# A second norm with a negated mean, z's high part on GpSimd, and a new order of all queues

### Which function is being tuned?

```python
# x, ctx: (16, 128, 256); W1: (1024, 256); W2: (256, 1024), ternary signs times powers of two
x = x + wkv(time_decay, time_first, k=layernorm(x), v=ctx)      # a recurrence over the 128 steps
h = einsum('bsd,fd->bsf', layernorm(x), W1)
a = gelu(clip(round(h / 0.1), -32768, 32767) * 0.1)
out = x + einsum('bsf,df->bsd', a, W2)
# layernorm: (x - mean) / sqrt(var + 1e-5)
```

### Which lines change?

The mean of norm 2 is negated in a small GpSimd operation, as that of norm 1 is already, and z is (x + (-mean)) * root where it was (x - mean) * root. The fp16 high part zT_hi is made by GpSimd from the fp32 zT in SBUF; ScalarE makes one copy of PSUM per group instead of two. VectorE's z_low waits for GpSimd instead of ScalarE. The lists of GpSimd, ScalarE, VectorE and TensorE have a new order.

```diff
-        nmean = sb("nmean", [P, NB])
+        nmean = sb("nmean", [P, 2, NB])
...
-            def variance_of(k, g, st):
+            def moments_of(k, g, st):
                 b = batches(g)
                 PL.tensor_scalar(ve[:, k, b], st[:, b, 2], 1.0 / C, EPS, ALU.mult, ALU.add).then_inc(moments[k], 1)
-            def root_of(k, g):
-                b = batches(g)
+                PL.tensor_scalar(nmean[:, k, b], st[:, b, 1], -1.0, 1.0, ALU.mult, ALU.mult).then_inc(moments[k], 1)
+                pool.wait_ge(moments[k], 2 * (g + 1))
                 PL.tensor_tensor(root[:, k, b], ve[:, k, b], minus_half[:], ALU.pow).then_inc(rooted[k], 1)
...
             def norm2(g):
...
-                    last = PL.tensor_scalar(z[g % 2][:, i, :], xs[:, b, :], st2[:, b, 1:2], root[:, 1, b:b + 1],
-                                            ALU.subtract, ALU.mult)
+                    last = PL.tensor_scalar(z[g % 2][:, i, :], xs[:, b, :], nmean[:, 1, b:b + 1],
+                                            root[:, 1, b:b + 1], ALU.add, ALU.mult)
                 last.then_inc(z_ready, 1)
+
+            def z_high(g):
+                pool.wait_ge(zT_ready, g + 1)
+                PL.tensor_scalar(zT_hi[g % 2][:], zT[g % 2][:], 1.0, 1.0, ALU.mult, ALU.mult).then_inc(zT_hi_ready, 1)
...
             def copy_z(g):
                 a.wait_ge(z_turned, g + 1)
                 if g >= 2:
                     a.wait_ge(h_ready, K * (g - 1))
-                if g >= WHOLE:
-                    S.activation(zT_hi[g % 2][:], ps_z[:], ACT.Copy, scale=Z_SCALE)
                 S.activation(zT[g % 2][:], ps_z[:], ACT.Copy, scale=Z_SCALE).then_inc(zT_ready, 1)
...
             def z_low(g):
-                v.wait_ge(zT_ready, g + 1)
+                v.wait_ge(zT_hi_ready, g - WHOLE + 1)
                 V.scalar_tensor_tensor(out=zT_lo[g % 2][:], in0=ps_z[:], scalar=Z_SCALE, in1=zT_hi[g % 2][:],
                                        op0=ALU.mult, op1=ALU.subtract).then_inc(zT_lo_ready, 1)
```

More of the change, by code:

```diff
@@ L147, in build_wkv_ffn @@
         zT_ready = sem("zT_ready")
+        zT_hi_ready = sem("zT_hi_ready")
         zT_lo_ready = sem("zT_lo_ready")
@@ L263, in norm1 @@
                 pool.wait_ge(stats1, g + 1)
[L264 to L267, removed]
+                moments_of(0, g, st1)
                 pool.wait_ge(rooted[0], g + 1)
-                PL.tensor_tensor(nmr1[:, b], nmean[:, b], root[:, 0, b], ALU.mult).then_inc(nmr1_ready, 1)
+                PL.tensor_tensor(nmr1[:, b], nmean[:, 0, b], root[:, 0, b], ALU.mult).then_inc(nmr1_ready, 1)
             def times_v(g):
@@ L278, in roots2 @@
                 pool.wait_ge(stats2, g + 1)
-                variance_of(1, g, st2)
-                pool.wait_ge(moments[1], g + 1)
-                root_of(1, g)
+                moments_of(1, g, st2)
             def norm2(g):
@@ L306, in _ @@
             times_v(2)
+            norm1(4)
+            norm1(5)
             times_v(3)
-            norm1(4)
+            times_v(4)
             roots2(0)
             norm2(0)
-            norm1(5)
-            times_v(4)
+            times_v(5)
             norm1(6)
+            norm1(7)
             roots2(1)
-            times_v(5)
             norm2(1)
-            norm1(7)
             times_v(6)
+            z_high(1)
             roots2(2)
             norm2(2)
+            times_v(7)
+            z_high(2)
             high_part(4)
@@ L324, in _ @@
             high_part(6)
+            norm2(3)
+            roots2(4)
+            z_high(3)
+            norm2(4)
             high_part(7)
[L326 to L329, removed]
             high_part(8)
             high_part(9)
+            z_high(4)
             high_part(10)
+            roots2(5)
+            norm2(5)
             high_part(11)
             high_part(12)
-            roots2(5)
             high_part(13)
-            norm2(5)
+            z_high(5)
+            roots2(6)
             high_part(14)
+            norm2(6)
             high_part(15)
             high_part(16)
-            roots2(6)
-            norm2(6)
             high_part(17)
             high_part(18)
+            z_high(6)
             high_part(19)
@@ L347, in _ @@
             high_part(21)
+            roots2(7)
             high_part(22)
+            norm2(7)
             high_part(23)
-            roots2(7)
-            norm2(7)
+            z_high(7)
             high_part(24)
@@ L439, in _ @@
             to_exp()
+            exp_k(0)
             coefficients()
-            exp_k(0)
             exp_k(1)
+            log_den(0, 0)
+            reciprocal(0, 0)
             exp_k(2)
-            log_den(0, 0)
             look_at_weights(0)
             log_den(0, 1)
-            reciprocal(0, 0)
             reciprocal(0, 1)
             look_at_weights(1)
+            weights(0)
             log_den(1, 0)
-            weights(0)
             exp_k(3)
+            reciprocal(1, 0)
+            exp_k(4)
+            weights(1)
+            weights(2)
             look_at_weights(2)
+            weights(3)
+            log_den(1, 1)
+            weights(4)
+            log_den(2, 0)
             look_at_weights(3)
[L455 to L459, removed]
             reciprocal(1, 1)
-            log_den(2, 0)
-            weights(4)
+            exp_k(5)
             copy_z(0)
+            log_den(2, 1)
             reciprocal(2, 0)
-            exp_k(4)
             weights(5)
-            log_den(2, 1)
-            quantise(0)
+            log_den(3, 0)
             weights(6)
@@ L471, in _ @@
             weights(7)
-            exp_k(5)
+            quantise(0)
+            exp_k(6)
             quantise(1)
+            reciprocal(3, 0)
             to_gelu()
             gelu(0)
-            quantise(2)
             gelu(1)
-            gelu(2)
             to_exp()
[L480 to L483, removed]
+            exp_k(7)
             log_den(3, 1)
             log_den(4, 0)
+            copy_z(1)
+            quantise(2)
             reciprocal(3, 1)
+            log_den(4, 1)
+            quantise(3)
             reciprocal(4, 0)
-            copy_z(1)
-            log_den(4, 1)
+            log_den(5, 0)
             reciprocal(4, 1)
             to_gelu()
+            gelu(2)
+            copy_z(2)
             gelu(3)
             quantise(4)
+            gelu(4)
             quantise(5)
-            gelu(4)
             gelu(5)
             quantise(6)
-            copy_z(2)
             gelu(6)
@@ L502, in _ @@
             to_exp()
-            exp_k(7)
-            log_den(5, 0)
+            reciprocal(5, 0)
+            log_den(5, 1)
             quantise(8)
-            reciprocal(5, 0)
+            log_den(6, 0)
+            reciprocal(5, 1)
+            copy_z(3)
             quantise(9)
[L508 to L511, removed]
             reciprocal(6, 0)
@@ L514, in _ @@
             log_den(6, 1)
-            quantise(11)
             reciprocal(6, 1)
@@ L518, in _ @@
             gelu(8)
+            quantise(11)
+            copy_z(4)
             gelu(9)
             quantise(12)
+            gelu(10)
+            gelu(11)
             quantise(13)
-            gelu(10)
-            copy_z(4)
-            gelu(11)
+            quantise(14)
             gelu(12)
-            quantise(14)
+            quantise(15)
             gelu(13)
             gelu(14)
-            quantise(15)
             quantise(16)
             gelu(15)
+            copy_z(5)
+            gelu(16)
             quantise(17)
-            gelu(16)
-            copy_z(5)
             quantise(18)
             gelu(17)
-            quantise(19)
-            gelu(18)
             to_exp()
             log_den(7, 0)
-            quantise(20)
+            quantise(19)
             reciprocal(7, 0)
             log_den(7, 1)
+            reciprocal(7, 1)
+            quantise(20)
+            to_gelu()
+            gelu(18)
+            gelu(19)
             quantise(21)
-            reciprocal(7, 1)
             copy_z(6)
-            to_gelu()
-            gelu(19)
             quantise(22)
             gelu(20)
-            quantise(23)
             gelu(21)
             gelu(22)
-            gelu(23)
+            quantise(23)
             quantise(24)
             quantise(25)
+            gelu(23)
+            gelu(24)
+            copy_z(7)
+            gelu(25)
             quantise(26)
-            gelu(24)
-            gelu(25)
-            copy_z(7)
             quantise(27)
             gelu(26)
+            quantise(28)
             gelu(27)
-            quantise(28)
             gelu(28)
@@ L674, in _ @@
             statistics1(0)
+            statistics1(1)
             signs()
-            statistics1(1)
+            statistics1(2)
             decay_rows()
-            statistics1(2)
             statistics1(3)
@@ L686, in _ @@
             combine(1, 0)
+            scan(1, 1)
             products(0)
-            scan(1, 1)
```

(156 more changed lines are left out.)

### What does the profiler show before the change?

How to read it: one execution, slowest core, us unless ns; L and a number is a source line. 1 busy time by engine, 2 the same in 40 slices (tenths; PEclk the granted TensorE clock), 3 DMA queues, 4 the chain that set the end, 5 groups by cost and what they waited for, 6 DMA issues and landing times.

```text
span 115.7 us, 1982 instructions
## 1 busy us (share of the span) xinstructions
PE 88.8 (77%) x675; PEld 75.1 (65%) x675; DVE 91.0 (79%) x140; ACT 83.1 (72%) x155; POOL 78.8 (68%) x110
## 2 busy tenths in 40 slices
PE   0025672573999997899791899999999996799980
PEld 0013551453888896788590789888888884788850
DVE  0357799999989999999989925995999891574641
ACT  4233869893999999989989429766999935386700
POOL 4358840979945989958999803898990889747210
PEclk9999999999999999999999599999999999999998
DMA  3799999100000000000000020002002020041022
GB/s 81 249 330 362 365 387 347 56 0 0 3 6 0 3 3 0 0 0 6 0 0 0 0 91 0 6 0 91 0 6 91 5 89 0 0 139 48 0 96 96
DMA packets 7859, 8.54 MB, mean 74 GB/s; under 512 B 420, under 2 KB 7592, under 8 KB 7848
## 3 DMA queue, kind: packets, MB, share of 16 engines
q1 hardware_dynamic: 7840, 8.39, 21.8%
q10 hardware_dynamic: 8, 0.00, 0.0%
HBM read 6.29 MB, written 2.10 MB: 73 GB/s over the span
## 4 chain that ended last, share of the span: by engine, by line
PE 33%; DVE 22%; POOL 18%; issue 10%; DMA 8%; SPq 4%; POOLq 1%; ACT 1%
PE ps_h L868 15%; PE ps_o L893 14%; POOL z L289 9%; DMA xs<-in_x 8%; DVE state L617 7%; POOL act_hi L297 6%; DVE numden L626 3%; DVE st L579 3%; PE ps_z L843 2%; DVE quot L636 2%; DVE y_neg L644 2%; DVE xs L651 2%; SPq L214 2%; SPq L211 2%; PE ps_y L831 2%
## 5 line engine op out<-in xcount | busy, mean ns | idle before, releaser
L297 POOL TENSOR_SCALAR act_hi<-act 128x512 f16<-128x512 f32 x28 | 22.4, 799 | 14.5 <-ACT act L435 13.0
L868 PE MATMUL ps_h<-zT_hi,w1T 128*128 128x256 f16 x112 | 26.4, 276 | 0.7 <-DVE zT_lo L659 0.7
L893 PE MATMUL ps_o<-w2T,act_hi 128*128 128x256 bf16 x112 | 26.6, 275 | 0.1
L893 PE MATMUL ps_o<-w2T,act_lo 128*128 128x256 bf16 x112 | 26.6, 275 | 0.0
L868 PE MATMUL ps_h<-zT_lo,w1T 128*128 128x256 f16 x112 | 26.3, 276 | 0.0
L428 ACT ACTIVATE hq<-ps_h 128x512 int16<-128x512 f32 x32 | 18.9, 592 | 10.2 <-PE ps_h L868 9.9
L664 DVE SCALAR_TENSOR_TENSOR act_lo<-act,act_hi 128x512 f16<-128x512 f32 x28 | 19.9, 715 | 7.9 <-POOL act_hi L297 7.9
L289 POOL TENSOR_SCALAR z<-xs,st,root 128x256 f32<-128x256 f32 x16 | 22.7, 1426 | 0.7
L617 DVE TENSOR_TENSOR_SCAN state<-decay_row,ps_wkv 128x512 f32<-128x512 f32 x16 | 19.4, 1210 | 0.0
L435 ACT ACTIVATE act<-hq 128x512 f32<-128x512 int16 x32 | 19.2, 629 | 0.2
L579 DVE BATCH_NORM_STATS2 st<-xs 128x6 f32<-128x512 f32 x16 | 11.2, 698 | 7.4 <-DMA xs<-in_x 7.4
(11 more groups left out here) (61 smaller groups left out, 155.5 us busy)
## 6 DMA issues: line engine op xcount, KB each, us to landing
xs<-in_x SPq DMA_DIRECT2D x8, 256.0 KB, 7.5
ev_nat<-in_ctx SPq DMA_DIRECT2D x8, 256.0 KB, 6.6
w_nat<-in_L_ffn_W SPq DMA_DIRECT2D x2, 1024.0 KB, 8.8
out_dram<-xs SPq DMA_DIRECT2D x8, 256.0 KB, 2.1
par_rows<-in_L_xattn_time_decay ACTq DMA_DIRECT2D x1, 1.0 KB
par_rows<-in_L_xattn_time_first ACTq DMA_DIRECT2D x1, 1.0 KB
```

What stands on the lines that cost most here:

```text
L297: PL.tensor_scalar(act_hi[:, m % A_BUF, :], act[:, m % A_BUF, :], A_SCALE, 1.0, ALU.mult, ALU.mult).then_inc(hi_ready, 1)
L868: last = PE.matmul(ps_h[:, m % 2, j * GT:(j + 1) * GT], high_words(weights) if split else weights, part[g % 2][:, h * GT:(h + 1) * GT], st ...
L893: last = PE.matmul(ps_o[:, g % 2, i * C:(i + 1) * C], part[:, m % A_BUF, j * GT + i * T:j * GT + (i + 1) * T], weights, start=(f == 0 and ...
```

### How long did it take before?

| | before |
|---|---|
| time, median of 3 runs | 117.81 us (116.53 to 119.49) |
| profiled execution | 117.51 us, span 115.7 us |
| TensorE matmul busy | 88.8 us, 77% |
| VectorE busy | 91.0 us, 79% |
| ScalarE busy | 83.1 us, 72% |
| GpSimd busy | 78.8 us, 68% |
| chain that ended last, by engine | PE 33%, DVE 22%, POOL 18%, issue 10%, DMA 8% |

### Faster or slower?

New time over old: 0.959, so faster.

| | before | after |
|---|---|---|
| time, median of 4 runs each | 117.93 us (116.53 to 119.49) | 112.89 us (112.23 to 114.21) |
| ratio after to before | | 0.959, 95% interval 0.947 to 0.971 |
| profiled execution | 117.51 us, span 115.7 us | 114.21 us, span 112.3 us |
| matmul, VectorE busy | 88.8 us, 91.0 us | 90.4 us, 94.1 us |
| ScalarE, GpSimd busy | 83.1 us, 78.8 us | 80.9 us, 74.7 us |

The change saves 5.0 us. The profiled execution of after is the longest of its four, so its span is compared with care. Three views of the kernel after answer to those of before. First the groups by line, as in the earlier trace rows (line, engine, operation, tiles and shapes; busy us, mean ns; idle before and its releaser).

A forecast was written before the change was run, and what follows sets the result against it. From about 45 to 65 us VectorE's full load and TensorE waiting for GpSimd's z were taken to hold the kernel; two thirds of TensorE's 6.5 us without work, 4.5 us, and nothing for order gave 113.3 us, between 109.5 and 118.0.

The forecast's parts named there:

- Subtract is the slow part, not the column scalars: In GpSimd's z, 1426 ns against 799 for act_hi, subtract was taken as slow, not the column scalars.
- The rival, that column scalars keep z at 1.4 us: On GpSimd, z stays slow, gets some 6 us more work, zT_hi queues; about 121 us. No chance of its own given.
- z would cost 0.4 us, half of act_hi, and all sixteen 16 us less: On GpSimd, add makes z cost about half of act_hi; a pair falls by some 2 us, all 16 by 16 us.
- TensorE's lack of work, 6.5 us in three stretches, bounds the gain, and two thirds of it come back: TensorE without work for 1.2, 3.7 and 1.6 us bounds what an earlier z brings; two thirds, 4.5 us, counted.
- the 1.6 and 3.2 forecast: The two pairs of z on the chain, 2.44 and 4.02 us, give back about 1.6 and 3.2 us.
- VectorE, full until 65 us: VectorE is full until 65 us and its work is not reduced, so only two thirds of 6.5 us were counted.
- The path from z to zT_lo keeps its length with zT_hi on GpSimd: For one group, ScalarE's zT_hi goes and a GpSimd step of like size comes, so the path keeps its length.
- Nothing for the order by itself: The new order of the engines' lists was counted as bringing nothing by itself.

### Why the prediction held, and where its sum was off

The main cause is the operation, not the order and not the relief of ScalarE: GpSimd's tensor_scalar with subtract and mult takes 1213 ns for 128x256, and with add and mult 547 ns, at the shortest. With add alone in the old order the kernel took 110.70 us, where the kernel before took 116.77 on the same chip; with subtract put back into the whole change it took 121.13. The rest of the change gives 2 to 3 us of that back: making zT_hi, the fp16 high part, on GpSimd and not on ScalarE costs more than the new order wins.

- **Subtract is the slow part, not the column scalars.** The prediction read this from z costing 1426 ns for half the elements of a scaling that costs 799. Right: with the same columns and only the operation changed, z goes from 547 to 1213 ns. The rival, that column scalars keep z at 1.4 us, did not come. Its price for a z that stays slow, about 121 us, was near: with subtract put back the median was 121.13 us.
- **z would cost 0.4 us, half of act_hi, and all sixteen 16 us less.** Too much. z takes 554 ns in the median and 624 in the mean, and GpSimd has 12.8 us less of it. The 799 ns that were halved are a mean over 619 to 1172 ns. And half the elements did not mean half the time: a GpSimd operation on 128x2 alone lasts 191 ns in this trace, so part of the price does not shrink with the size. An estimate from these, 191 ns and half of the rest of 619, is 405 ns; what else z pays up to 547, the column scalars for one, no run shows.
- **TensorE's lack of work, 6.5 us in three stretches, bounds the gain, and two thirds of it come back.** The bound held as a number, but its reason missed a term, and the share was too small for the operation. Add alone brought 6.1 us by the medians (116.77 - 110.70), 5.5 by the ratio. Of this the two pairs of z on the chain gave 1.34 and 2.91 us, a little less than the 1.6 and 3.2 forecast, and over 45 to 105 us TensorE lacked work for 4.6 us less. The term left out is TensorE's clock: behind its wait of 2.86 us for z the kernel before ran four steps at a lower granted clock in 3.37 us, which took 1.97 with add alone, 1.4 us less. VectorE, full until 65 us, was not in the way: from 52 to 64 us the chain of the kernel before runs through GpSimd.
- **The path from z to zT_lo keeps its length with zT_hi on GpSimd.** This step failed. On ScalarE the high part is made right behind the copy on the same engine; on GpSimd it waits in a list behind z and act_hi, takes 895 ns instead of 592, and slows VectorE beside it. With that move alone undone the kernel took 111.33 us where the kernel after took 113.19 on the same chip, 1.9 us less (2.9 by the ratios); in the old order, with the steps put in by hand, the move cost 6.8 us, and there zT_hi took only 618 ns, so it was the wait and not the duration.
- **Nothing for the order by itself.** Right where zT_hi stays on ScalarE: 110.70 us in the old order and 110.83 in the new. With zT_hi on GpSimd the order matters: about 4 us by the medians (117.49 in the old order with those places, 113.19 in the new one), on two chips whose medians of the kernel before lie 0.5 us apart.

The forecast of 113.3 us lies 0.4 us from the measured 112.89, and that closeness is luck: two errors met in it, 4.5 us for the add where it brought 5.5 to 6.1, and nothing for the move where it cost 2 to 3.

The Trainium skill, page "GPSIMD Engine Reference", section "Specifications", says that GpSimd shares its SBUF interfaces with VectorE and that the two collide when a VectorE instruction has two SBUF inputs. The trace agrees: VectorE's product of two SBUF tensors lasts 1.21 us with GpSimd idle and 1.62 beside zT_hi.

### What carries over to other kernels?

Compare what one engine asks for like operations: a group that costs twice as much for half the elements is worth a rewrite in another form, here a negated mean and an add, before any order is touched. Measure each part of a combined change by itself; here one part was worth about 6 us, and what came with it took 2 to 3 us back. A small step moved to an engine that works a list in fixed order can cost its wait in that list and what it does to the neighbour, and not only its own duration.

### What did the runs show of the hardware?

- GpSimd's TENSOR_SCALAR on 128x256 fp32 with two column scalars takes 1213 ns at the shortest with subtract and mult, and 547 ns with add and mult.
- On 128x512 with two constants, mult and mult, it takes 618 ns (zT_hi on GpSimd with add, in the old order). The Trainium skill, page "GPSIMD Engine Reference", section "Elementwise — side-by-side cycle accounting", gives 768 ns predicted and 769 measured for 512 elements in a tight loop unrolled by four, as its best case; this operation took less, and whether it runs in such a loop no run here shows.
- A collision of GpSimd with VectorE lengthens either of the two. In the kernel after, one zT_hi took 1.19 us instead of 0.62 under a product that kept its 1.19 us, while a product that began beside an ev_nat that had just started took 2.33 us and ev_nat kept its 1.27. That the one which comes first goes through is how these records read; no run tested it.
- TensorE's granted clock was at its lower level, half of full speed, from about 64 us in the profiled execution of the kernel before, behind a wait of 2.86 us without work. Four steps then took 3.37 us that took 1.97 at full clock in the kernel with add alone.
